# Bias added by VectorE, states summed with a repeated operand, a mean moved and taps scaled on three engines, in an audio tower layer on eight cores

## The chip, the cores and the metric

The kernel runs on the 8 cores of one Trainium2 chip. Each core computes its own part of the output, and no core waits for another. The time is that of the slowest core, in device microseconds (us).

## What is computed

The input x has 4 sequences of 750 positions with 64 channels. The reference, cut to what matters here:

```python
w_eff = cos(phases) * w_real - sin(phases) * w_imag          # (64, 64, 16)
h = conv1d(x, w_eff)                                         # 16 taps, 735 positions remain
n = layernorm(h)
q, k, v = split(n @ Wqkv + bqkv, 3)
M[i, j] = 0.99 ** (i - j) if i >= j else 0
h = h + ((q @ k.T) / 8 * M) @ v                              # linear attention
h = h + block(layernorm(h))    # rmsnorm, rope, softmax attention, 8 experts with top 2
```

The layernorm of the second part takes out the mean over the channels of h, so the kernel never needs h itself there but h without its mean, and the mean apart for the output.

## The kernel before

Two cores share a sequence: a core takes every second position as its own and holds the other positions beside them, since the attention needs all keys. The 128 partitions are two sides of 64 channels: the side OWN (partitions 0 to 63) and the side OTHER. The free dimension has W = 384 positions, worked in two halves of 192, each of PER_HALF = 3 chunks of 64.

There is no scheduler. Each engine has a program written out by hand, and the engines meet at semaphores; within an engine the order of the code is the order of the work. PSUM has 8 banks, `bank(n)`, whose use is also laid out by hand. The names that are needed below:

- SP issues the input transfers in one queue: the phases, x for the first half, the last half of the taps (`taps_in[2]`, for the pairs 4 to 7), x for the second half, the constants `norm_t`, the bias and `q_decay_t`. Later constants and weights follow when `conv_done` and `qk_done` allow it. ACT issues the first two quarters of the taps.
- `w_conv` are the effective taps, in 8 pairs. ACT scales the real part by the cosine (`scale_real`), and DVE adds the imaginary part times the sine, one instruction each for a pair. Between the sine and the later functions ACT loads a table.
- `convolve` on PE: four matmuls for each pair in all, two for each half of the positions. `center(n)`, `variance(n)` and the ACT instructions between them make the layernorm of half n; `first_norm` on DVE writes `xn1`.
- `linear_qk(n)` makes q and k with channels on partitions; `take_q` on DVE and a bias step on DVE or ACT evict them as `q_lin` and `k_lin`. `linear_kv(n)` makes k and v with tokens on partitions, as `k_tok` and `v_tok` (v times `k_decay`, which is 0.99 to the power of minus the position, with its mean over the channels in the 65th column). `add_bias(n)` puts the bias of k and v into the bank ahead of it, as a matmul of a tile with two rows of ones (`first_row`) with the bias in a high and a low part (`bias_parts`).
- `local_scores(n)` and `mask_p` treat the positions inside a chunk, `states(n)` sum k times v over the chunks ahead of a chunk, `linear_out(n)` puts both together in bank n, on top of the centered h that `add_cent1` placed there.
- `means(n)` makes the mean over the channels of h and of the linear attention as one row in bank 7; ACT copies it to `base`.
- After a normalisation (`xn2`) come projections, rope (`turned`, `rot`), the spread of its results by head (`rot_hi`, `rot_lo`), and their evictions `q_t` on ACT and `k_t` on DVE. `raw_scores` are the first scores of the softmax attention; their maximum is taken by DVE (`neg_max`).
- `keep_clock(count)` issues matmuls of a tile of zeros, `idle`, whose results nobody reads.

PE's program in this part, before:

```python
            center(1)
            linear_qk(0)
            variance(1)
            linear_kv(0)
            add_bias(1)
            local_scores(0)
            linear_qk(1)
            linear_kv(1)
            states(0)
            local_scores(1)
```

In the profile a float32 matmul has two records, so a line shows twice as many of them as the program has matmuls. Line numbers of the kernel before: convolve L857, center L866, variance L871, add_bias L876, linear_qk L882, linear_kv L891, local_scores L900, states L912, means L944 to L951, the projections L998 and L1002.

## Time and profile before

| what | value |
|---|---|
| time, median of 3 runs | 73.65 us (73.26 to 74.8) |
| profiled execution | 73.39 us |
| its span on the slowest core (core 5) | 71.6 us |
| spans of the 8 cores | 70.9 to 71.6 us |
| PE busy | 65.1 us, 91% |
| DVE busy | 39.0 us, 54% |
| ACT busy | 35.9 us, 50% |
| GpSimd (POOL) busy | 8.5 us, 12% |
| chain that ended last, by engine | PE 74%, DVE 10%, ACT 6%, DMA 4% |

The span runs from the first to the last instruction of a core; what the profiled execution's time has beyond it lies around it. Busy time of PE says little by itself, since matmuls are pipelined and the ends of their records are modelled. A timeline row has the start in us, the busy time in us, the engine, the line, the operation, output and inputs, their shapes, the number of instructions that were merged and, in brackets, how long the engine had been idle and which instruction released it. PEld is the weight load of PE. In names of tiles the numbers are left out: `xn` stands for xn1 and xn2.

### The profile page before, as it was taken

To read this page: it belongs to the slowest core of one execution; us is meant where nothing else is said; L and a number is where in the kernel's file an instruction comes from. 1 tells how busy PE (TensorE), PEld (TensorE's weight loads), DVE (VectorE), ACT (ScalarE), POOL (GpSimd) and SP (SyncE) were. 2 spreads that over 40 slices of the span, in tenths; PEclk is the share of its full clock that TensorE was granted. 3 is DMA by queue.
4 is the path that set the end of the run, shared out by engine and by line. 5 is a ranking of instruction groups with operands and counts; after the bars stand their busy time and mean duration, and the time that the engine had idled before them with its cause. 6 is when DMAs were issued, how large, how long until landed. Compare 5 with 4: busy or idle time off the path is not lost.

```text
span 71.6 us, 1456 instructions; the slowest of 8 cores (70.9 to 71.6 us)
## 1 busy us (share of the span) xinstructions
PE 65.1 (91%) x552; PEld 39.4 (55%) x552; DVE 39.0 (54%) x112; ACT 35.9 (50%) x89; POOL 8.5 (12%) x25
## 2 busy tenths in 40 slices
PE   3999699999999999998989999899999999999900
PEld 1334576558777749635557777666646553424300
DVE  4262855128640035999999851054478079896020
ACT  0629813536512296685035847828799992400020
POOL 6400000000008940000222420000000000000000
PEclk9999999999999999999999999999999999999999
DMA  0998602850039930000000000000000000000002
GB/s 0 157 206 226 200 15 40 320 218 0 0 68 313 388 141 0 0 9 0 0 0 0 0 9 0 0 0 0 0 0 9 0 0 0 0 0 0 0 0 53
DMA packets 1752, 4.25 MB, mean 59 GB/s; under 512 B 337, under 2 KB 914, under 8 KB 1746
## 3 DMA queue, kind: packets, MB, share of 16 engines
q1 hardware_dynamic: 1458, 3.90, 18.1%
q10 hardware_dynamic: 288, 0.26, 1.3%
q8 instruction: 4, 0.07, 0.4%
q14 instruction: 2, 0.02, 0.1%
HBM read 4.07 MB, written 0.09 MB: 58 GB/s over the span
## 4 chain that ended last, share of the span: by engine, by line
PE 74%; DVE 10%; ACT 6%; DMA 4%; issue 1%; DVEq 0%
PE psum L857 7%; PE psum L1218 7%; PE psum L1238 6%; PE psum L1247 5%; DVE neg_max L706 5%; PE psum L1063 5%; PE psum L1080 4%; DMA conv_t<-in_conv_c 4%; DVE k_t L695 3%; PE psum L891 2%; PE psum L900 2%; PE psum L998 2%; PE psum L912 2%; ACT L398 2%; PE psum L1066 2%; PE psum L866 2%
## 5 line engine op out<-in xcount | busy, mean ns | idle before, releaser
L516 ACT ACTIVATE probs<-psum 128x768 f32<-128x768 f32 x8 | 6.2, 809 | 3.7 <-PE psum L1063 2.0
L846 PE MATMUL psum<-idle 128*128 128x512 bf16 x17 | 6.7, 543 | 1.2 <-DVE idle L566 1.2
L706 DVE TENSOR_REDUCE neg_max<-psum 128x1 f32<-128x768 f32 (+2 forms) x8 | 7.1, 952 | 0.1
L857 PE MATMUL psum<-x_in,w_conv 128*64 128x192 f32 x64 | 6.4, 344 | 0.6 <-DVE w_conv L603 0.6
L857 PEld LDWEIGHTS psum<-x_in,w_conv 128*64 128x64 f32 x64 | 4.5, 143 | 2.8 <-DVE w_conv L603 0.9
L824 DVE TENSOR_TENSOR hid<-psum,hid 128x368 f32<-128x368 f32 x12 | 5.5, 529 | 0.1
L553 ACT ACTIVATE hid<-psum 128x368 f32<-128x368 f32 x12 | 4.7, 476 | 1.4 <-PE psum L1218 1.4
L1063 PE MATMUL psum<-q_t,k_t 128*128 128x256 f32 (+1 forms) x20 | 5.1, 360 | 0.3 <-DVE neg_max L706 0.3
L1218 PE MATMUL psum<-flat,w_t 64*128 64x112 f32 (+5 forms) x48 | 5.3, 399 | 0.0
L1035 PE MATMUL psum<-k_t,q_t 128*128 128x512 f32 (+1 forms) x16 | 4.8, 401 | 0.4 <-DVE k_t L695 0.4
L1238 PE MATMUL psum<-routed,w_t 64*128 64x368 f32 (+1 forms) x32 | 4.6, 494 | 0.0
L846 PEld LDWEIGHTS psum<-idle 128*128 128x128 bf16 x17 | 2.0, 126 | 4.3 <-issue 2.8
L1247 PE MATMUL psum<-hid,w_t 128*64 128x368 f32 x24 | 3.9, 476 | 0.0
L1063 PEld LDWEIGHTS psum<-q_t,k_t 128*128 128x128 f32 x20 | 3.4, 194 | 0.9 <-issue 0.6
L562 ACT ACTIVATE odd_sum<-psum 64x368 f32<-64x368 f32 x1 | 0.5, 474 | 6.4 <-PE psum L1247 6.4
L350 POOL MEMSET q_t<- 64x1536 f32 x1 | 1.4, 1372 | 19.1 <-DVE p_lin L630 19.1
L1035 PEld LDWEIGHTS psum<-k_t,q_t 128*128 128x128 f32 x16 | 2.8, 195 | 1.3 <-issue 0.6
L1218 PEld LDWEIGHTS psum<-flat,w_t 64*128 64x128 f32 (+1 forms) x48 | 2.4, 158 | 1.9 <-issue 0.9
L818 DVE TENSOR_TENSOR routed<-psum,flat 128x368 f32<-128x368 f32 x4 | 2.1, 539 | 2.5 <-PE psum L1226 2.5
L672 DVE SCALAR_TENSOR_TENSOR xn<-psum,attn_t,rsn 128x192 f32<-128x192 f32 x2 | 0.8, 418 | 4.7 <-ACT rsn L438 4.7
L1037 PE MATMUL psum<-neg_q,eye_b 128*128 128x256 bf16 x12 | 3.3, 283 | 0.0
L1080 PE MATMUL psum<-probs,v_aug 128*32 128x112 f32 (+2 forms) x80 | 3.1, 289 | 0.2 <-ACT probs L516 0.2
(173 smaller groups left out, 119.9 us busy)
## 6 DMA issues: line engine op xcount, KB each, us to landing
attn_t<-in_attn_c SPq DMA_DIRECT2D x1, 993.0 KB, 5.8
w_t<-in_w SPq DMA_DIRECT2D x1, 768.0 KB, 6.9
out_t<-in_out_c SPq DMA_DIRECT2D x1, 424.0 KB, 5.3
w_t<-in_w SPq DMA_DIRECT2D x1, 384.0 KB, 7.4
norm_t<-in_norm_c SPq DMA_DIRECT2D x1, 292.0 KB, 7.0
conv_t<-in_conv_c ACTq DMA_DIRECT2D x2, 128.0 KB, 4.2
conv_t<-in_conv_c SPq DMA_DIRECT2D x1, 256.0 KB, 5.6
x_in<-in_x_first SPq DMA_DIRECT2D x1, 200.0 KB, 4.5
```

The lines of the kernel that those rows point to most:

```text
L516: nc.scalar.activation(probs[:, some, g], bank(first, first + 2).rearrange("p a t -> p (a t)")[:, 0:768], ACT.Exp).then_inc(probs_ready, 1)
L553: nc.scalar.activation(hid[:, m], bank(GATE_BANKS[m // 2][m % 2])[:, 0:USED], ACT.Silu).then_inc(silu_ready, 1)
L706: nc.vector.tensor_reduce(neg_max[:, i, heads[0]:heads[-1] + 1], src.rearrange("p (h t) -> p h t", t=w), AX.X, ALU.max, negate=True).then_ ...
L824: nc.vector.tensor_tensor(hid[:, m], bank(UP_BANKS[m // 2][m % 2])[:, 0:USED], hid[:, m], ALU.mult)\
L846: nc.tensor.matmul(bank(n), idle[:, 0:128], idle[:], start=True, stop=True)
L857: last = nc.tensor.matmul(bank(n)[SIDES[s], 0:HALF], w_conv[:, j, :], x_in[n][:, s, j:j + HALF], start=(j == 0), stop=(j == PAIRS - 1))
L1035: nc.tensor.matmul(place, q_t[:, hh, 128 * i:128 * i + 128], keys, start=True, stop=not diag)
L1063: last = nc.tensor.matmul(place, k_t[:, g, m, s, :], q_t[:, 2 * g:2 * g + 2, t0:t0 + w], start=True, stop=not diag)
L1080: last = nc.tensor.matmul(bank(2 - some // 2)[HG * hh:HG * hh + HG, t0:t0 + used], v_aug[:, s, m, g, :], probs[:, some, g, at + w * of_two ...
L1218: last = nc.tensor.matmul(bank(GATE_BANKS[j][k])[at, tokens], w13_t[side, 128 * m + at.start:128 * m + at.stop], flat[side, tokens], start ...
L1238: last = nc.tensor.matmul(bank(UP_BANKS[j][k])[at, 0:USED], w13_t[side, 128 * m + at.start:128 * m + at.stop], routed[side, expert // 2], ...
L1247: done = nc.tensor.matmul(bank(1)[side, 0:USED], w2_t[:, m, :], hid[:, m], start=(m == 1), stop=j == JOBS - 1)
```

## The change

1. The bias of k and v comes as a tile with the same row in all 128 partitions. GpSimd multiplies its v part by `k_decay` once (`late_bias`). DVE evicts k with the bias added (`take_k`, which ACT did before without a bias), and v chunk by chunk as v times `k_decay` plus `late_bias`. Both `add_bias` matmuls, `first_row` and `bias_parts` are gone, and each matmul of `linear_kv` starts its own sum.
2. `k_lin` of the first half is made by ACT in one instruction, between the copies of the second half and its logarithm; before, DVE made it in two.
3. `states` multiplies the keys of a chunk once with that chunk's v, repeated for all later chunks by a stride of zero, in place of one matmul for each pair of chunks.
4. The matmul that puts the mean of h into bank 7 moves from the start of `means(0)` to behind the spread matmuls; a matmul of `idle` opens the bank instead. ACT copies the mean after the `q_t` evictions, and the raw scores that use bank 7 wait for it. The filler matmuls at `stacks` go from 4 to 1.
5. The pairs 4 and 5 of the taps are scaled by GpSimd. ACT scales 0 to 3 ahead of its table load and 6 and 7 after it.

```diff
+POOL_PAIRS = (4, 5)
-IDLE = {"start": 11, "sq2": 0, "xn2": 0, "rot": 0, "stacks": 4, "yn": 1, "x3": 1}
+IDLE = {"start": 11, "sq2": 0, "xn2": 0, "rot": 0, "stacks": 1, "yn": 1, "x3": 1}
...
-            sp.dma_start(bias_t[:], bias_row).then_inc(bias_in, 16)
+            sp.dma_start(bias_t[:], bias_c).then_inc(bias_in, 16)
...
             pool.wait_ge(pool_made, 2)
+            pool.wait_ge(sines, 1)
+            pool.wait_ge(taps_in[2], 16)
+            for pair in POOL_PAIRS:
+                nc.gpsimd.tensor_scalar(taps[:, pair // 2, 0, pair % 2], taps[:, pair // 2, 0, pair % 2], trig[:, 0, pair:pair + 1],
+                                        None, ALU.mult).then_inc(pool_scaled, 1)
+            pool.wait_ge(norm_in, 16)
+            pool.wait_ge(v_centered, 2)
+            nc.gpsimd.tensor_tensor(late_bias[:], bias_t[:, C:].unsqueeze(1).broadcast_to([128, NCH, C + 1]),
+                                    part["k_decay"].unsqueeze(2).broadcast_to([128, NCH, C + 1]), ALU.mult)\
+              .then_inc(late_bias_made, 1)
...
             act.wait_ge(sines, 1)
-            scale_real(0)
+            for pair in range(POOL_PAIRS[0]):
+                scale_real(pair)
             nc.scalar.preload_act_table_set("natural_log_exp_and_others")
-            for n in range(1, PAIRS // 2):
-                scale_real(n)
+            for pair in range(POOL_PAIRS[-1] + 1, PAIRS):
+                scale_real(pair)
...
                 nc.scalar.activation(cent1[:, half(n)], bank(2 + n)[:, 0:HALF], ACT.Copy).then_inc(cent1_ready, 1)
+                if n:
+                    act.wait_ge(qk_done, 1)
+                    nc.scalar.activation(k_place(0), k_bank(), ACT.Identity, bias=part["lin_b"][OTHER]).then_inc(k_lin_ready, 1)
...
+            def take_k(n):
+
+                v.wait_ge(kv_done, n + 1)
+                v.wait_ge(v_centered, 2)
+                nc.vector.tensor_tensor(k_tok[:, chunks(n)], key_chunks(n)[:, :, 0:C],
+                                        bias_t[:, 0:C].unsqueeze(1).broadcast_to([128, PER_HALF, C]), ALU.add)\
+                  .then_inc(k_tok_ready, 1)
...
-                v.wait_ge(k_tok_ready, n + 1)
-                nc.vector.tensor_tensor(v_tok[:, chunks(n)], key_chunks(n)[:, :, C:],
-                                        part["k_decay"][:, chunks(n)].unsqueeze(2).broadcast_to([128, PER_HALF, C + 1]),
-                                        ALU.mult).then_inc(v_tok_ready, 1)
+                v.wait_ge(late_bias_made, 1)
+                for c in range(PER_HALF):
+                    at = PER_HALF * n + c
+                    nc.vector.scalar_tensor_tensor(out=v_tok[:, at], in0=key_chunks(n)[:, c, C:],
+                                                   scalar=part["k_decay"][:, at:at + 1], in1=late_bias[:, at],
+                                                   op0=ALU.mult, op1=ALU.add).then_inc(v_tok_ready, 1)
...
-                for c in range(PER_HALF - n):
-                    for b in range(c + 1):
-                        last = nc.tensor.matmul(bank(2 + n)[0:64, (C + 1) * c:(C + 1) * (c + 1)], k_tok[:, first + b, :],
-                                                v_tok[:, first + b, :], start=(b == 0), stop=(b == c))
+                pe.wait_ge(v_tok_ready, PER_HALF * (n + 1))
+                first, count = PER_HALF * n, PER_HALF - n
+                for b in range(count):
+                    later = bank(2 + n)[0:64, (C + 1) * b:(C + 1) * count].rearrange("p (c n) -> p c n", n=C + 1)
+                    last = nc.tensor.matmul(later, k_tok[:, first + b, :],
+                                            v_tok[:, first + b].unsqueeze(1).broadcast_to([128, count - b, C + 1]),
+                                            start=(b == 0), stop=(b == count - 1))
...
                 if n == 0:
-                    nc.tensor.matmul(bank(7)[0:1, 0:W], part["average"][:, 0:1], h[:], start=True, stop=False)
+                    nc.tensor.matmul(bank(7)[0:1, 0:W], idle[:, 0:1], idle[:, 0:W], start=True, stop=False)
...
+            def mean_of_h():
+
+                nc.tensor.matmul(bank(7)[0:1, 0:W], part["average"][:, 0:1], h[:], start=False, stop=True).then_inc(mean_done, 1)
...
-            pe.wait_ge(consts_made, CONSTS_MADE)
-            pe.wait_ge(v_centered, 2)
-            pe.wait_ge(bias_made, 2)
-            add_bias(0)
             center(1)
             linear_qk(0)
             variance(1)
+            pe.wait_ge(v_centered, 2)
             linear_kv(0)
-            add_bias(1)
             local_scores(0)
...
+                if 7 in raw_banks(n):
+                    pe.wait_ge(mean_ready, 1)
...
+            mean_of_h()
             pe.wait_ge(v_ready, 2)
-            pe.wait_ge(mean_ready, 1)
             keep_clock(IDLE["stacks"], 6)
```

PE, from the last three pairs of the second convolution to the states of the first half, before:

```order
L857 MATMUL psum<-x_in,w_conv 64x192 x6
L876 MATMUL psum<-bias_parts,first_row 128x388
L866 MATMUL psum<-h,norm_t 128x192
L882 MATMUL psum<-xn,norm_t 128x192 x2
L871 MATMUL psum<-sq,norm_t 128x192
L891 MATMUL psum<-norm_t,xn 64x129 x6
L876 MATMUL psum<-bias_parts,first_row 128x388
L900 MATMUL psum<-q_lin,k_lin 128x128 x3
L882 MATMUL psum<-xn,norm_t 128x192 x2
L891 MATMUL psum<-norm_t,xn 64x129 x6
L912 MATMUL psum<-v_tok,k_tok 64x65 x6
```

and the same place now:

```order
L860 MATMUL psum<-x_in,w_conv 64x192 x6
L869 MATMUL psum<-h,norm_t 128x192
L881 MATMUL psum<-xn,norm_t 128x192 x2
L874 MATMUL psum<-sq,norm_t 128x192
L890 MATMUL psum<-norm_t,xn 64x129 x6
L899 MATMUL psum<-q_lin,k_lin 128x128 x3
L881 MATMUL psum<-xn,norm_t 128x192 x2
L890 MATMUL psum<-norm_t,xn 64x129 x6
L911 MATMUL psum<-v_tok,k_tok 64x195
L911 MATMUL psum<-v_tok,k_tok 64x130
L911 MATMUL psum<-v_tok,k_tok 64x65
```

The two bias matmuls are gone, the rest keeps its order, and six matmuls of 65 columns have become three of 195, 130 and 65.

DVE, from the first normalisation of half 0 to the mask of half 1, before:

```order
L609 TENSOR_TENSOR xn<-psum,rs 128x192
L615 SCALAR_TENSOR_TENSOR q_lin<-psum,norm_t,q_decay_t 64x384
L660 TENSOR_SCALAR k_lin<-psum,norm_t 64x3x64 x2
L609 TENSOR_TENSOR xn<-psum,rs 128x192
L623 TENSOR_TENSOR v_tok<-psum,norm_t 128x195
L615 SCALAR_TENSOR_TENSOR q_lin<-psum,norm_t,q_decay_t 64x384
L630 TENSOR_TENSOR p_lin<-psum,norm_t 128x384
L623 TENSOR_TENSOR v_tok<-psum,norm_t 128x195
L630 TENSOR_TENSOR p_lin<-psum,norm_t 128x384
```

and now:

```order
L612 TENSOR_TENSOR xn<-psum,rs 128x192
L618 SCALAR_TENSOR_TENSOR q_lin<-psum,norm_t,q_decay_t 64x384
L612 TENSOR_TENSOR xn<-psum,rs 128x192
L627 TENSOR_TENSOR k_tok<-psum,bias_t 128x192
L636 SCALAR_TENSOR_TENSOR v_tok<-psum,norm_t,late_bias 128x65 x3
L618 SCALAR_TENSOR_TENSOR q_lin<-psum,norm_t,q_decay_t 64x384
L643 TENSOR_TENSOR p_lin<-psum,norm_t 128x384
L627 TENSOR_TENSOR k_tok<-psum,bias_t 128x192
L636 SCALAR_TENSOR_TENSOR v_tok<-psum,norm_t,late_bias 128x65 x3
L643 TENSOR_TENSOR p_lin<-psum,norm_t 128x384
```

k_lin has left DVE, k_tok has come to it, and each v_tok is three instructions where it was one.

GpSimd at the start of the program, before:

```order
L345 MEMSET v_aug 128x384
L347 MEMSET k_t 64x1536 [waits pool_made]
L350 MEMSET q_t 64x1536 [waits p_masked,pool_made]
L352 MEMSET v_aug 128x12 [waits pool_made]
L354 MEMSET base 64x384 [waits pool_made]
```

and now:

```order
L342 MEMSET v_aug 128x384
L344 MEMSET k_t 64x1536 [waits pool_made]
L349 ISA
L349 TENSOR_SCALAR conv_t<-conv_t 128x64 [waits taps2_in,sines,pool_made]
L349 TENSOR_SCALAR conv_t<-conv_t 128x64
L353 TENSOR_TENSOR late_bias<-bias_t,norm_t 128x390 [waits v_centered,norm_in]
L357 MEMSET q_t 64x1536 [waits p_masked]
L359 MEMSET v_aug 128x12 [waits pool_made]
L361 MEMSET base 64x384 [waits pool_made]
```

Two scalings and one product stand where GpSimd only waited for the masks.

## Rows read from the trace of the kernel before

**Rows 1.** Spans and granted clock by core.

```profile
core 5: 71.6 us, clock 1.000
core 7: 71.4 us, clock 1.000
```

**Rows 2.** Timeline of core 5, the start of the program.

```profile
1.64 0.43 SPq L328 DMA_DIRECT2D conv_t<-in_conv_c  x1
...
5.77 1.28 ACT L398 ACT_TABLE_LOAD   x1
...
7.07 1.54 ACT L393 ACTIVATE conv_t<-conv_t 128x64 f32<-128x64 f32 x6
7.51 1.44 DVE L603 SCALAR_TENSOR_TENSOR w_conv<-conv_t 128x64 f32<-128x64 f32 x6 [1.37 <-ACT conv_t L393]
...
7.85 2.83 PE L857 MATMUL psum<-x_in,w_conv 128*64 128x192 f32 x32 [0.56 <-DVE w_conv L603]
9.64 0.22 DVE L638 TENSOR_REDUCE v_sum<-norm_t 128x1 f32<-128x64 f32 x1 [0.69 <-DMA norm_t<-in_norm_c]
```

**Rows 3.** DMA issues of core 5: size, us from issue to landing.

```profile
conv_t<-in_conv_c SPq DMA_DIRECT2D x1, 256.0 KB, 5.6
```

**Rows 4.** Timeline of core 7, the last taps.

```profile
7.51 1.06 ACT L393 ACTIVATE conv_t<-conv_t 128x64 f32<-128x64 f32 x4 [0.29 <-DMA conv_t<-in_conv_c]
...
8.29 1.83 PEld L857 LDWEIGHTS psum<-x_in,w_conv 128*64 128x64 f32 x24 [0.36 <-DVE w_conv L603]
```

**Rows 5.** Timeline of core 5, GpSimd's operations with two inputs.

```profile
36.92 0.20 POOL L373 TENSOR_TENSOR max_parts<-neg_max,max_parts 128x2 bf16<-128x2 f32 x1
...
40.68 1.00 POOL L378 TENSOR_TENSOR base<-cent,x 64x384 f32<-64x384 f32 x1
```

**Rows 6.** Chain that ended last, core 5: start, length, what.

```profile
10.68 0.52 PE psum L866 x2
...
14.04 0.34 ACT h L405
...
16.87 0.37 PE psum L876
17.24 0.75 PE psum L900 x5
...
19.23 0.84 PE psum L912 x12
...
22.34 0.49 PE psum L912 x6
...
25.58 0.74 PE psum L944 x2
...
26.96 1.50 PE psum L998 x8
```

**Rows 7.** Timeline of core 5, 13.9 to 26.1 us.

```profile
13.92 0.44 PE L876 MATMUL psum<-bias_parts,first_row 128*128 128x388 f32 x1
...
16.16 0.42 ACT L411 ACTIVATE rs<-psum,eps 128x192 f32<-128x192 f32 x1 [0.56 <-PE psum L871]
...
17.02 0.36 DVE L609 TENSOR_TENSOR xn<-psum,rs 128x192 f32<-128x192 f32 x1
17.34 0.36 DVE L623 TENSOR_TENSOR v_tok<-psum,norm_t 128x195 f32<-128x195 f32 x1
...
18.48 0.61 DVE L615 SCALAR_TENSOR_TENSOR q_lin<-psum,norm_t,q_decay_t 64x384 f32<-64x384 f32 x1 [0.78 <-PE psum L882]
...
26.03 0.42 DVE L672 SCALAR_TENSOR_TENSOR xn<-psum,attn_t,rsn 128x192 f32<-128x192 f32 x1 [4.50 <-ACT rsn L438]
```

**Rows 8.** Timeline of core 5, between the spread matmuls and the raw scores.

```profile
30.36 0.48 ACT L463 ACTIVATE base<-psum 1x384 f32<-1x384 f32 x1
...
30.98 1.02 PE L846 MATMUL psum<-idle 128*128 128x512 bf16 x4
31.06 1.94 DVE L695 CAST k_t<-psum 64x768 fp32r<-64x768 f32 x2
```

104 lines of the change are left out of this document (38 added, 66 removed).

## The prediction

> **What bounds the kernel now.** I read the spans of the cores first, then the chain of work that ended last, then the timelines of the engines beside it. The eight cores run the same program on their own data and end within 0.7 us; the slowest sets the time, core 5 with a span of 71.6 us, and core 7 has 71.4 us [rows 1]. Clock 1.000 in both says that TensorE was granted its full clock. The profiled execution took 73.39 us, so 1.8 us lie outside the span.
>
> In the chain from 10.7 us to the eviction of the keys, what the reader is to see is that the rows follow one another without gaps and are PE rows: in this stretch a matmul that is taken off PE is worth its time, unless PE then waits for ACT or DVE [rows 6]. Before that stretch it is different. PE has no work between the second and the third pair of taps: ACT loads a table from 5.77 us for 1.28 us, scales six pairs from 7.07 us, DVE makes `w_conv` from 7.51 us, and PE goes on at 7.85 us [rows 2]. And on core 7 a transfer is in this place: ACT waits for the third part of the taps until 7.51 us and PE starts on pair 4 at 8.29 us, 0.78 us behind the landing [rows 4].
>
> **The change part by part.**
>
> *Taps on three engines.* ACT now scales pairs 0 to 3 ahead of its table load, GpSimd pairs 4 and 5, ACT 6 and 7 behind it. One scaling follows the other in 0.24 us (six end 1.54 us after the first began, each 0.33 us long), a product on DVE likewise (six in 1.44 us), and PE needs 2.83 / 8 = 0.354 us for a pair [rows 2]. Pairs 2 and 3 are ready before 7 us, when PE is through with the first two. The table load then ends near 7.6 us, pair 6 is scaled by 7.95 us and its `w_conv` ready near 8.3 us; PE wants it later than that in all cases below. What decides is pair 4: it needs the third part of the taps, which on core 5 was issued at 1.64 us and landed 5.6 us later, at 7.24 us [rows 2, 3]. The trace has no scaling by GpSimd. Its nearest rows are a two-input operation on 2 columns, 0.20 us, and one on 384 columns, 1.00 us [rows 5]; between them 64 columns would take 0.20 + 62 x 0.80 / 382 = 0.33 us. The operation has one input, so the range is 0.20 to 0.33 us from these rows, and I take 0.3 us, nearer to the upper row because it has the tensor operands in it. So pair 4 can start on PE at landing + 0.3 + 0.11 (signal to DVE, as 7.07 + 0.33 to 7.51) + 0.28 + 0.06 = landing + 0.75 to 0.8 us. On core 5 that is 8.0 us; before, PE reached pair 4 at 7.85 + 2 x 0.354 = 8.56 us. Gain on core 5: 0.5 us. On core 7 it is 7.5 + 0.8 = 8.3 us, and before it was 8.29 us: gain 0. The constants' transfer landed at 9.6 us on core 5 [rows 2], and PE would ask for it at 10.6 - 0.5 = 10.1 us, so it does not take the gain back. What matters is the slowest core after the change, and there I count nothing for this part on core 7.
>
> *The wider bias transfer.* 128 rows in place of one, behind the constants in the same queue. Nothing on the chain reads it before linear_kv(0); v_centered comes after four short DVE steps that begin at 9.6 us [rows 2], some 4 us ahead of the first normalisation. Cost 0; it would have to land 3 us late to be seen. The product that makes `late_bias` on GpSimd is 390 columns with two inputs, about the 1.00 us of [rows 5], and has from about 11 us to 17.4 us.
>
> *The two bias matmuls.* The first one began at 13.92 us and took 0.37 to 0.44 us, but PE had to wait for the copy of h by ACT, 14.04 to 14.38 us, before center(1) anyway [rows 6, 7]. Its removal gives 0. The second stood on the chain at 16.87 us for 0.37 us [rows 6]. What follows it, local_scores(0), waits for k_lin and q_lin. k_lin(0) is now one ACT instruction of about 0.6 us, from the end of linear_qk(0) near 15.6 us: ready at 16.2 us, in time for 16.87 us. Queued behind it on ACT is the logarithm of the second half, which started at 16.16 us [rows 7]: delayed by 0 to 0.05 us. The normalised second half was ready at 17.02 + 0.36 = 17.38 us [rows 7]; linear_qk(1) would now begin at 16.87 + 0.75 = 17.62 us, 0.2 us later than that. Gain 0.37 us, cover 0.2 us.
>
> *k_tok and v_tok on DVE.* Behind xn1(1) come k_tok (192 columns, 0.36 us like v_tok now) and three products of 65 columns. For one of them the rows bound 0.24 us (the distance of the `w_conv` products) to 0.36 us (195 columns from PSUM); I take 0.25 us, since 65 columns are nearest to the 64 of `w_conv` [rows 2, 7]. v_tok(0) is ready at 17.38 + 0.36 + 3 x 0.25 = 18.5 us, and at 18.8 us by the upper bound. States(0) would start at 19.23 - 0.37 = 18.86 us. So it is hidden with 0.1 to 0.35 us to spare. take_q(1) moves from 18.48 us to the same 18.5 us [rows 7], its reader local_scores(1) stands behind the states. The second half has more room: states(1) came at 22.34 us [rows 6].
>
> *States with a repeated operand.* 12 records of 65 columns took 0.84 us, 0.070 us each [rows 6]; now there are six, twice 195, 130 and 65 columns: the same 780 columns. What a record of a given width costs: 384 columns took 0.74 / 2 = 0.37 us. The line through both is 0.009 us + 0.94 ns per column, which gives 0.79 us. For states(1) six records took 0.49 us; four with 390 columns give 0.40 us. Gain 0.05 + 0.09 = 0.14 us. The bounds: the pair of center(0), 192 columns, took 0.52 us [rows 6]; with 0.26 us for each 195 and the line for the rest, states(0) would be 0.08 us slower than now; if the fixed share of a small record is larger than the line says, the two groups win 0.3 us. The Trainium skill, page "TensorE: Matmul & The Clock Gate", section "Back-to-back issue gap", puts a stream's gap at columns over 2.4 GHz plus some 2.5 ns, so by it merging saves only that small term for each record, 0.02 us in all; the row of 0.070 us for 65 columns is over twice the 30 ns of that rule, so in size the trace does not agree; that columns and not their number of matmuls set the cost it shows too.
>
> *Mean of h moved.* In means(0) the two records of 0.74 us stood ahead of the other small ones; xn2 of the first half was ready at 26.03 + 0.42 = 26.45 us and the projections began at 26.96 us in the chain [rows 6, 7]. Now one bfloat16 matmul of 384 columns opens the bank. Four of 512 columns took 1.02 us [rows 8], so it costs 384 / 512 x 0.25 = 0.19 us. PE is free 0.55 us earlier and then waits for xn2: it wins 26.96 - 26.5 = 0.4 to 0.45 us, I take 0.4. From there DVE's turn and rot follow the projections, and all shift by the same. The mean comes back behind the spread matmuls as 0.74 us of PE time, together with one filler in place of four: 0.74 + 0.25 = 1.0 us, as long as the 1.02 us before, and it lies beside the first k_t eviction, 1.94 / 2 us [rows 6, 8]. Cost 0. ACT's copy of the mean (0.48 us) moves from in front of the q_t copies, where it ended 0.2 us before them, to behind them; its reader is the fourth raw score, about 1 us later than the copy's end.
>
> **The sum.** 0.37 + 0.14 + 0.4 = 0.9 us on every core, plus 0.5 us on core 5 alone. Core 5: 71.6 - 1.4 = 70.2 us. Core 7: 71.4 - 0.9 = 70.5 us, now the slowest. So the span shrinks by 1.1 us and the profiled time becomes 73.39 - 1.1 = 72.3 us. The median of the three runs, 73.65 us, is 0.26 us above the profiled one; by it the same sum gives 72.5 us. I forecast 72.3 us. A difference of 2% (1.5 us) is about what a measurement of this kernel can tell from no change, and the forecast lies just inside it.
>
> **The rivals.**
>
> *All cores get the front gain.* If the transfers land as early as on core 5 or earlier, or GpSimd's 0.2 us holds, the slowest core has 0.9 + 0.5 us, and the upper bound of the states adds 0.15: 73.39 - 1.5 = 71.8 to 71.9 us. For it speaks that landings differ from run to run; against it that of two slow cores one shows no room.
>
> *GpSimd is late with pairs 4 and 5.* Both run one after the other behind the landing. On core 7 the first convolution ends at 7.5 + 2P + 0.45 + 3 x 0.354 = 9.0 + 2P, before at 8.29 + 1.42 = 9.7 us. Up to P = 0.35 us nothing is lost; P = 0.6 us loses 0.5 us, and the time is 73.0 us. A mechanism for it: DVE makes `w_conv` of the pairs before at that moment, reading two SBUF tensors, and if both engines wait for one another P grows. No row before shows GpSimd at such work with DVE beside it. The Trainium skill, "GPSIMD Engine Reference", section "Specifications", has it so: GpSimd's SBUF interfaces are shared with VectorE, with contention against instructions that have two SBUF inputs; no run shown so far can say.
>
> *Slower than before.* The same place with another size: from P = 0.85 us the loss 2P - 0.7 is over the 0.9 us won elsewhere, and at P = 1.2 us the time is 73.39 - 0.9 + 1.7 = 74.2 us. To be 2% slower, P must be over 1.5 us, longer than the 1.00 us that 384 columns with two inputs take [rows 5].
>
> *DVE becomes the bound at the states.* If one v_tok product takes 0.36 us and k_lin on ACT pushes the logarithm further than 0.05 us, states(0) starts up to 0.3 us late and the sum is 0.6 to 0.7 us: 72.7 us.
>
> **How the numbers follow.** Forecast case 0.45; front gain on all cores 0.23; GpSimd late 0.15; DVE the bound 0.1; slower 0.07. Faster by over 2% is the second case and a third of the first: 0.39. Slower by over 2% is a part of the last: 0.04. Within 2%: 0.57. The range of 8 in 10 goes from 71.5 us (the front case with the best bounds) to 73.3 us (GpSimd late, with the median's 0.26 us on it).
>
> **What would show it.** Right: no row for the bias matmuls; PE on the third pair before 7.1 us on core 5 and on pair 4 at landing + 0.8 us on late cores; GpSimd's scalings of 0.2 to 0.35 us; local_scores(0) straight behind linear_kv(0); states(0) without a wait for v_tok, 0.8 us long; projections starting on xn2's release; PE's stretch between the spread matmuls and the first raw score as before. Wrong: a wait of DVE for GpSimd behind pair 3, a wait of PE for v_tok or q_lin, states records over 0.26 us, a raw score that waits for the mean, or a granted clock below 1 behind the spread, where three fillers are gone.

## The result, and the profile after

| | before | after |
|---|---|---|
| median, 15 runs of each | 73.59 us (73.11 to 74.96) | 72.94 us (72.56 to 73.4) |
| ratio to before, 95% interval | | 0.9926 (0.99 to 0.9951) |
| span of the slowest core, profiled execution | 71.6 us (core 5) | 71.2 us (core 4) |

By the medians the changed kernel is 0.65 us faster, by the ratio 0.54 us: half or less of the 1.3 us that the forecast took off the median before. Three of the 15 runs of before (74.79 to 74.96 us) lie over 1.5% above its fastest; they count in this median and not in the ratio, and no ratio or mean below counts such a run. The forecast of 72.3 us was 0.64 us too low; the time lies in its range and within 2% of before.

The slowest core in the profile after:

```profile
core 4: 71.2 us, clock 1.000
```

The slowest core was core 5 [rows 1] and is now core 4. So the same core cannot be compared; what can is a stretch between two events that every core has. I cut each span in three: from its start to `center(0)`, from there to the first eviction of the keys (`k_t`), and the rest. The starts of the rows of the timelines give, for the eight cores:

| stretch | before | after |
|---|---|---|
| `center(0)` begins, core 0 to 7 | 10.27 9.96 10.13 10.52 9.91 10.61 10.00 10.40 | 10.47 9.91 10.38 10.23 10.91 10.46 10.74 10.03 |
| its mean, its latest | 10.22, 10.61 us | 10.39, 10.91 us |
| `center(0)` to `k_t` | 20.45 to 20.47 us | 19.73 to 19.76 us |
| `k_t` to the end | 40.51 to 40.57 us | 40.48 to 40.59 us |

The middle lost 0.71 us in the mean (0.69 to 0.74 us by core), the end nothing. The front came out later by 0.17 us in the mean and by 0.30 us for the latest core: 0.30 - 0.71 = -0.41 us, beside 71.6 to 71.2 us. Everything that is left of the story lies in the first two rows of this table.

**The front.** Timeline of core 4 after: start, busy time, engine, operation, in brackets the idle time and who ended it.

```profile
1.64 0.43 SPq L325 DMA_DIRECT2D conv_t<-in_conv_c  x1
...
5.78 1.28 ACT L404 ACT_TABLE_LOAD   x1
7.71 0.59 ACT L398 ACTIVATE conv_t<-conv_t 128x64 f32<-128x64 f32 x2 [0.65 <-DMA conv_t<-in_conv_c]
7.89 0.87 POOL L349 TENSOR_SCALAR conv_t<-conv_t 128x64 f32<-128x64 f32 x2 [5.30 <-DMA conv_t<-in_conv_c]
8.44 1.03 DVE L606 SCALAR_TENSOR_TENSOR w_conv<-conv_t 128x64 f32<-128x64 f32 x4 [2.34 <-POOL conv_t L349]
...
8.78 2.21 PE L860 MATMUL psum<-x_in,w_conv 128*64 128x192 f32 x24 [1.71 <-DVE w_conv L606]
...
10.91 0.59 PE L869 MATMUL psum<-h,norm_t 128*128 128x192 f32 x2
```

ACT and GpSimd wait here for the same transfer. ACT starts at 7.71 us, GpSimd at 7.89 us. The first `w_conv` of the last four comes at 8.44 us, so pair 4 reaches PE at 8.78 us, 1.1 us behind the landing; with ACT as the scaler it was 0.78 us [rows 4]. PE sits idle for 1.71 us before it. The chain that ended last runs through this place; on core 5 before it ran through ACT's table load at 5.77 us instead [rows 2]. The chain after, on core 4:

```profile
1.64 6.04 DMA conv_t<-in_conv_c
7.89 0.46 POOL conv_t L349
8.44 0.30 DVE w_conv L606
8.78 2.21 PE psum L860 x24
...
19.25 0.81 PE psum L911 x6
...
22.33 0.48 PE psum L911 x4
```

The chain before, on core 5, begins with the phases, a small transfer:

```profile
0.75 2.83 DMA conv_t<-in_conv_c
```

It landed at 3.6 us, later than on any other core of that execution, and everything up to the table load follows from it. So the slowest core before was not late by the third taps part, and the slowest core after is.

The length of the scaling, in the groups of core 4 (count, busy us, mean ns of one, idle before):

```profile
L349 POOL TENSOR_SCALAR conv_t<-conv_t 128x64 f32<-128x64 f32 x2 | 0.9, 446 | 5.3 <-DMA conv_t<-in_conv_c 5.3
L398 ACT ACTIVATE conv_t<-conv_t 128x64 f32<-128x64 f32 x6 | 1.7, 340 | 0.7 <-DMA conv_t<-in_conv_c 0.6
L606 DVE SCALAR_TENSOR_TENSOR w_conv<-conv_t 128x64 f32<-128x64 f32 x8 | 1.9, 281 | 3.2 <-POOL conv_t L349 2.3 <-ACT conv_t L398 0.8
```

446 ns on GpSimd against 340 ns on ACT; the two other cores whose group I read, 0 and 6, have 443 and 445 ns. The distance from the landing of the third taps part to `center(0)` shows what it does on all eight: 3.2 to 3.3 us on every core after (mean 3.22 us). Before, it was 2.93 to 2.98 us on the cores 0, 3 and 7, where the landing had the last word, and up to 3.49 us where ACT's six scalings had it (mean 3.15 us). So the change helped where ACT had the last word and cost 0.27 us where the transfer had it, and the slowest core after is one where the transfer is late.

**The middle.** Timeline of core 4 after, the bias, k_lin and the states:

```profile
15.98 0.58 ACT L419 ACTIVATE k_lin<-psum,norm_t 64x384 f32<-64x384 f32 x1
16.35 0.88 PE L890 MATMUL psum<-norm_t,xn 64*64 64x129 f32 x12
...
17.16 0.93 PE L899 MATMUL psum<-q_lin,k_lin 64*128 64x128 f32 x6
...
17.71 0.35 DVE L627 TENSOR_TENSOR k_tok<-psum,bias_t 128x192 f32<-128x192 f32 x1
...
17.98 0.66 DVE L636 SCALAR_TENSOR_TENSOR v_tok<-psum,norm_t,late_bias 128x65 f32<-128x65 f32 x3
...
19.18 0.88 PE L911 MATMUL psum<-v_tok,k_tok 128*64 128x195 f32 x6
```

`local_scores(0)` follows `linear_kv(0)` at once, with no bias matmul between. v_tok(0) is complete at 18.64 us, 0.5 us ahead of the states. The states take 0.81 and 0.48 us in the chain above, where they took 0.84 and 0.49 us [rows 6]. And the same timeline at the second normalisation and at the raw scores:

```profile
25.49 0.32 PE L944 MATMUL psum<-idle 128*1 128x384 bf16 x1
...
26.01 0.42 DVE L675 SCALAR_TENSOR_TENSOR xn<-psum,attn_t,rsn 128x192 f32<-128x192 f32 x1 [4.49 <-ACT rsn L443]
...
26.48 1.27 PEld L994 LDWEIGHTS psum<-xn,attn_t 128*128 128x128 f32 x8 [0.21 <-DVE xn L675]
...
30.53 0.81 PE L955 MATMUL psum<-h,norm_t 128*1 128x384 f32 x2
30.65 1.94 DVE L698 CAST k_t<-psum 64x768 fp32r<-64x768 f32 x2
...
31.77 0.58 PE L1033 MATMUL psum<-k_t,q_t 128*128 128x512 f32 x2 [0.43 <-DVE k_t L698]
...
32.37 0.48 ACT L472 ACTIVATE base<-psum 1x384 f32<-1x384 f32 x1
```

The projections start on the release by xn2, 0.05 us after its end, where they stood 0.5 us behind it before [rows 6, 7]. The mean of h is back at 30.53 us, beside the eviction of k_t, and the raw scores wait for k_t and not for it.

### The profile page after: what moved, and what is told of

Read it like the earlier page. It is cut to its first block, busy times and chain, and to the rows that moved or that the text cites. A ratio compares the mean times of both kernels' runs of the same rounds, so it can differ in the third digit from the quotient of the medians.

```text
span 71.2 us, 1428 instructions; the slowest of 8 cores (70.2 to 71.2 us)
## 1 busy us (share of the span) xinstructions
PE 62.5 (88%) x538; PEld 38.4 (54%) x540; DVE 36.9 (52%) x110; ACT 35.5 (50%) x86; POOL 10.2 (14%) x28
## 4 chain that ended last, share of the span: by engine, by line
PE 69%; DVE 10%; DMA 8%; ACT 4%; issue 2%; SPq 1%; POOL 1%; POOLq 0%; DVEq 0%; ACTq 0%
DMA conv_t<-in_conv_c 8%; PE psum L1216 7%; PE psum L860 6%; PE psum L1236 6%; PE psum L1245 5%; DVE neg_max L709 5%; PE psum L1061 5%; PE psum L1078 4%; DVE k_t L698 3%; PE psum L899 2%; PE psum L890 2%; PE psum L994 2%; PE psum L911 2%; PE psum L1064 2%; PE psum L869 2%
## 5 line engine op out<-in xcount | busy, mean ns | idle before, releaser
L849 PE MATMUL psum<-idle 128*128 128x512 bf16 x12 | 4.6, 552 | 1.2 <-DVE idle L571 1.2
L606 DVE SCALAR_TENSOR_TENSOR w_conv<-conv_t 128x64 f32<-128x64 f32 x8 | 1.9, 281 | 3.2 <-POOL conv_t L349 2.3
```

The lines of the kernel that those rows point to most:

```text
L849: nc.tensor.matmul(bank(n), idle[:, 0:128], idle[:], start=True, stop=True)
```

## The experiments

All edits are against the kernel after, except where said. In the first four the question is the front, in the next four the middle, and the last four look for a better front. The first four share one set of runs of before (73.55 us), the next four one run (73.76 us, so they are read from their profiles), the last four another set (73.60 us). Every run also lists the spans of its eight cores; their means stand in a table behind the last experiment.

### The taps as before

```diff
-            for pair in range(POOL_PAIRS[0]):
+            for pair in range(2):
                 scale_real(pair)
             nc.scalar.preload_act_table_set("natural_log_exp_and_others")
-            for pair in range(POOL_PAIRS[-1] + 1, PAIRS):
+            for pair in range(2, PAIRS):
                 scale_real(pair)
```

and GpSimd's two scalings are gone.

> The changed kernel with the taps scaled as before (all on ACT, table load after pairs 0 and 1); everything else as changed. Theory (GpSimd is late: it begins 0.2 us after the landing and takes 0.46 us, so pair 4 is on PE 1.1 us after the landing against 0.78 us with ACT): cores with a late landing win 0.3 us against the changed kernel, the ratio to before is that of the middle of the program alone, 0.7 of 73.5 us, about 0.990. Rival (the middle was mis-sized and GpSimd does no harm, its cores would wait for the transfer anyway): ratio as the changed kernel, 0.9926, or above.

Measured: 72.72 us, ratio 0.9893 (0.9845 to 0.9942). `center(0)` begins at 10.23 us in the mean and at 10.79 us at the latest; from there to `k_t` it is 19.75 us as after. In its core 7 the landing binds:

```profile
6.62 3.78 PE L852 MATMUL psum<-x_in,w_conv 128*64 128x192 f32 x40 [0.54 <-DMA x_in<-in_x_first]
6.78 1.70 ACT L393 ACTIVATE conv_t<-conv_t 128x64 f32<-128x64 f32 x6 [0.42 <-DMA conv_t<-in_conv_c]
...
10.33 0.59 PE L861 MATMUL psum<-h,norm_t 128*128 128x192 f32 x2
```

The third part landed at 7.44 us, and `center(0)` is 2.89 us behind it, not 3.2. The median is 0.2 us lower without the new taps than with them, but the intervals of the two ratios overlap (0.99 to 0.9951 with them), so the times alone leave the sign open. The spans of the cores do not: over all cores and runs they are 70.66 us in the mean with the new taps and 70.41 us without them. In this kernel's slowest core, core 3, it is again ACT that has the last word: its table load ends at 7.22 us, and its six scalings follow without a stop.

### The kernel before with the new taps

The other direction: the kernel before, with the scaling on three engines and nothing else of the change.

```diff
+            for pair in POOL_PAIRS:
+                nc.gpsimd.tensor_scalar(taps[...], taps[...], trig[:, 0, pair:pair + 1], None, ALU.mult)...
```

> The kernel before with the taps change alone (GpSimd pairs 4 and 5, ACT the others around the table load). Theory: on cores with a late landing 0.3 us slower than before, on early ones equal or 0.3 us faster; as the slowest core counts, ratio 1.002 to 1.004. Rival (my prediction's own term: gain up to 0.5 us on cores like core 5, 0 on the others): ratio 0.996 to 1.000.

Measured: 73.60 us, ratio 1.0022 (0.9994 to 1.0051); `center(0)` to `k_t` 20.45 us as before. By this interval the taps win 0.05 us at most and cost up to 0.4 us; the spans of the cores are 71.32 us in the mean, against 71.19 us before, so they cost. With this run and the one above, both halves of the change stand by themselves: 0.9893 x 1.0022 = 0.9915, beside the 0.9926 measured for both. All the gain is in the middle.

### ACT scales four pairs ahead of its table load, and the rest behind it

The taps as on ACT alone, but with the order that the change gave the table load; this parts the order from GpSimd.

```diff
-            for pair in range(POOL_PAIRS[0]):
+            for pair in range(4):
...
-            for pair in range(POOL_PAIRS[-1] + 1, PAIRS):
+            for pair in range(4, PAIRS):
```

> The changed kernel without GpSimd in the taps: ACT scales pairs 0 to 3, loads its table, scales 4 to 7. Theory: pair 4 starts on PE at the later of landing + 0.78 us and end of the table load + 0.8 us; both end near 7.1 to 8.2 us, so center(0) comes 0.2 to 0.3 us earlier than in the changed kernel and the ratio is 0.988 to 0.990. Rival (the order of the table load is what matters, not the engine): as the changed kernel.

Measured: 73.54 us, ratio 0.9991 (0.9959 to 1.0024). Both numbers of the expectation missed: the kernel is slower than the changed one. Core 5 shows why:

```profile
6.46 0.59 ACT L393 ACTIVATE conv_t<-conv_t 128x64 f32<-128x64 f32 x2 [1.35 <-DMA conv_t<-in_conv_c]
...
7.06 1.28 ACT L399 ACT_TABLE_LOAD   x1
...
8.35 1.06 ACT L393 ACTIVATE conv_t<-conv_t 128x64 f32<-128x64 f32 x4
...
9.14 2.18 PE L852 MATMUL psum<-x_in,w_conv 128*64 128x192 f32 x24 [1.02 <-DVE w_conv L598]
```

ACT is in order. The pairs 2 and 3 wait until 6.46 us for the second taps part, and the table load, which needs nothing, waits behind them: it ends at 8.34 us, and pair 4 comes to PE at 9.14 us although its taps had landed at 6.74 us. Over the cores the load ends at 7.33 to 8.34 us, where it ended at 6.35 to 7.05 us before. The rule of the expectation, load's end + 0.8 us, holds here (8.34 and 9.14 us); what does not follow from it is a gain of 0.2 to 0.3 us. Load's end + 0.8 us is earlier than landing + 1.1 us only where the load ends less than 0.3 us behind the landing, and here it ends 1.6 us behind. In the kernel after the load also ends late, 7.06 to 8.19 us, but there it is covered, because only the pairs 6 and 7 are behind it.

### DVE scales the pairs 4 and 5

Everything as after, except for the engine of the two scalings.

```diff
-                nc.gpsimd.tensor_scalar(taps[...], taps[...], trig[:, 0, pair:pair + 1], None, ALU.mult)...
+                        nc.vector.tensor_scalar(taps[...], taps[...], trig[:, 0, pair:pair + 1], None, ALU.mult)...
```

> The changed kernel with pairs 4 and 5 scaled by DVE, which has nothing else to do then, in place of GpSimd. Theory: pair 4 is ready for PE at landing + 0.2 (two scalings) + 0.25 + 0.3 + 0.1, about 0.7 us, 0.4 us earlier than with GpSimd on every core; time 0.3 to 0.4 us below the changed kernel, ratio to before 0.987 to 0.989. Rival (PE's first convolution would wait for something else, such as the constants' transfer at 9.1 to 10.0 us): not more than 0.1 us below.

Measured: 72.63 us, ratio 0.9893 (0.9852 to 0.9935); `center(0)` in the mean at 10.07 us, and 3.0 us behind the landing in the mean, against 3.22 us with GpSimd. That is about half of the 0.4 us that the theory gave. On the cores 1, 2 and 7 the table load ends only at 8.1 to 8.2 us, and on 1 and 7 PE now waits for pair 6 behind it, 0.16 and 0.29 us. Core 7:

```profile
6.80 1.28 ACT L399 ACT_TABLE_LOAD   x1
...
8.89 1.52 PE L859 MATMUL psum<-x_in,w_conv 128*64 128x192 f32 x16 [0.29 <-DVE w_conv L605]
```

So GpSimd was the first hindrance, and the late table load the next one behind it.

### The states as before

```diff
-                for b in range(count):
-                    later = bank(2 + n)[...].rearrange("p (c n) -> p c n", n=C + 1)
-                    last = nc.tensor.matmul(later, k_tok[:, first + b, :], v_tok[:, first + b]...broadcast_to(...))
+                for c in range(PER_HALF - n):
+                    for b in range(c + 1):
+                        last = nc.tensor.matmul(bank(2 + n)[...], k_tok[:, first + b, :], v_tok[:, first + b, :], ...)
```

> The changed kernel with the states summed as before (six and three matmuls of 65 columns). From center(0) to the first k_t eviction the changed kernel takes 19.75 us, before 20.45 us. My prediction's term: 0.14 us longer, 19.89 us. Rival, from the changed kernel's trace (records of equal total width cost the same, states(0) 0.82 us against 0.84 us): 19.77 to 19.80 us.

Measured: 73.38 us in one run; `center(0)` to `k_t` 19.78 to 19.79 us on all cores, against 19.73 to 19.76 us. By the means over the cores (19.784 and 19.745 us) the repeated operand is worth 0.04 us. Timeline of core 4:

```profile
19.57 0.91 PE L911 MATMUL psum<-v_tok,k_tok 128*64 128x65 f32 x12
...
22.68 0.56 PE L911 MATMUL psum<-v_tok,k_tok 128*64 128x65 f32 x6
```

The next matmul of PE starts at 20.41 and at 23.17 us: 0.84 us for half 0, where it is 0.82 us after (19.18 to 20.00 us), and 0.49 us for half 1, where it is 0.48 us after.

### The mean of h back in its place

```diff
-                    nc.tensor.matmul(bank(7)[0:1, 0:W], idle[:, 0:1], idle[:, 0:W], start=True, stop=False)
+                    nc.tensor.matmul(bank(7)[0:1, 0:W], part["average"][:, 0:1], h[:], start=True, stop=False)
```

and the idle matmul stands where the mean was.

> The changed kernel with the mean of h back at the start of means(0) and the matmul of zeros behind the spread instead. If the projections then wait for PE again, the stretch from center(0) to k_t is 0.4 us longer, 20.15 us; if it was something else that brought them forward, 19.75 us.

Measured: 73.62 us in one run; `center(0)` to `k_t` 20.13 us (20.12 to 20.15), 0.39 us more than after. Core 4:

```profile
25.51 0.81 PE L944 MATMUL psum<-h,norm_t 128*1 128x384 f32 x2
...
26.89 1.57 PE L994 MATMUL psum<-xn,attn_t 128*128 128x192 f32 x8
```

xn2 ends at 26.46 us, much as after, and the projections start 0.43 us behind it, not 0.05 us.

### Matmuls in the places of the bias

Two matmuls of a tile of zeros, as wide as the bias matmuls (388 columns) and in their places; nobody reads them.

```diff
+            nc.tensor.matmul(bank(6)[:, 0:388], zero_row[:, 0:128], zero_row[:], start=True, stop=True)
             center(1)
...
             linear_kv(0)
+            nc.tensor.matmul(bank(7)[:, 0:388], zero_row[:, 0:128], zero_row[:], start=True, stop=True)
             local_scores(0)
```

> The changed kernel with two matmuls of a tile of zeros, of the size of the old bias matmuls, at both old places; the bias is still added by DVE. If the second one's PE time is all that the removal won, the stretch is 0.37 us longer, 20.12 us. If the 0.06 us by which h of the second half now comes later is due to PE having nothing queued behind the convolution, the copy of h starts 3.42 us behind center(0) again and not 3.48 us, and the stretch is 20.06 us.

Measured: 73.59 us in one run; `center(0)` to `k_t` 20.09 to 20.11 us, 0.35 us more than after. Core 4, where `center(0)` began at 10.30 us:

```profile
13.62 0.44 PE L967 MATMUL psum<-zero_row 128*128 128x388 f32 x1
13.79 0.33 ACT L414 ACTIVATE h<-psum 128x192 f32<-128x192 f32 x1 [0.32 <-PE psum L862]
...
16.55 0.44 PE L973 MATMUL psum<-zero_row 128*128 128x388 f32 x1
16.93 0.82 PE L901 MATMUL psum<-q_lin,k_lin 64*128 64x128 f32 x5
```

The second one costs 0.38 us of PE, the first nothing. But something else stays: ACT copies the second half of h at 13.79 us, 3.49 us behind `center(0)`. After it is 3.48 to 3.49 us too, and before it was 3.42 to 3.43 us. The 0.06 us by which this copy comes later in the changed kernel do not come from PE standing idle in the place of the first bias matmul; with a matmul in that place they stay.

### A wait on ACT moved

The change gave ACT a wait for the constants (`norm_in`) ahead of the copy of h, since k_lin reads one of them. The copy then has two semaphores to wait for. Here the wait stands at k_lin itself:

```diff
-                if n:
-                    act.wait_ge(norm_in, 16)
...
                 if n:
+                    act.wait_ge(norm_in, 16)
                     act.wait_ge(qk_done, 1)
```

> The changed kernel with ACT's wait for the constants moved from ahead of the copy of h of the second half to ahead of k_lin. If the second wait on that copy costs the 0.06 us, the copy starts 3.42 us behind center(0) as before the change, and the stretch to k_t is 19.69 us. Rival (PE's empty queue): 3.48 us and 19.75 us.

Measured: 73.17 us in one run; the copy is 3.42 to 3.43 us behind `center(0)` again, and the stretch to `k_t` falls to 19.69 to 19.72 us. Core 4, where `center(0)` began at 10.65 us:

```profile
14.08 0.33 ACT L411 ACTIVATE h<-psum 128x192 f32<-128x192 f32 x1 [0.27 <-PE psum L859]
```

The constants had landed over 4 us earlier, so this is not a wait for data: the second semaphore ahead of that instruction costs 0.06 us by itself. It stood on the chain, since `center(1)` waits for this copy; of the 0.06 us, 0.04 us arrive at `k_t` (19.705 us in the mean, against 19.745 us). By the means over the cores the four parts of the middle are 0.349 (bias) + 0.386 (mean) + 0.039 (states) - 0.040 (the wait) = 0.734 us, beside 0.710 us measured for all of them together (20.455 - 19.745 us).

### DVE scales four pairs

With the table load ahead of all that waits for the second and third taps parts: ACT scales 0 and 1, loads the table, scales 6 and 7; DVE scales 2 to 5. The wait of the experiment above is moved too, here and in the three that follow.

```diff
-POOL_PAIRS = (4, 5)
+POOL_PAIRS = (2, 3, 4, 5)
...
+                if 2 * n in POOL_PAIRS:
+                    for pair in (2 * n, 2 * n + 1):
+                        nc.vector.tensor_scalar(taps[...], taps[...], trig[:, 0, pair:pair + 1], None, ALU.mult)...
```

> The changed kernel with the real parts of pairs 2 to 5 scaled by DVE, ACT's table load behind pairs 0 and 1 as in the kernel before, ACT scaling 6 and 7, no GpSimd in the taps; and ACT's wait for the constants moved behind the copy of h. Theory (table load hidden behind the second part's landing, pair 4 on PE 0.65 to 0.7 us behind the third part's landing): center(0) 2.9 us behind that landing on every core, against 3.2 us in the changed kernel; with 0.05 us from the wait the ratio to before is 0.986 to 0.989. Rival (the slowest core is set by how late the transfers land, whatever scales them): ratio as e1, 0.9893.

Measured: 72.30 us (six runs), ratio 0.9818 (0.9778 to 0.9857), below the 0.986 to 0.989 that was expected. Core 7:

```profile
4.91 1.28 ACT L399 ACT_TABLE_LOAD   x1
...
7.67 0.59 ACT L393 ACTIVATE conv_t<-conv_t 128x64 f32<-128x64 f32 x2 [1.48 <-DMA conv_t<-in_conv_c]
7.67 0.42 DVE L596 TENSOR_SCALAR conv_t<-conv_t 128x64 f32<-128x64 f32 x2 [0.74 <-DMA conv_t<-in_conv_c]
8.00 0.86 DVE L604 SCALAR_TENSOR_TENSOR w_conv<-conv_t 128x64 f32<-128x64 f32 x4
...
8.33 2.17 PE L858 MATMUL psum<-x_in,w_conv 128*64 128x192 f32 x24 [0.68 <-DVE w_conv L604]
```

DVE starts with ACT at 7.67 us and has both pairs scaled in 0.42 us. Pair 4 is on PE 0.7 us behind the landing. `center(0)` follows the landing by 2.83 us in the mean; with GpSimd it was 3.22 us. The distance came as expected (2.9 us), but it was subtracted from too short a one: 3.22 - 2.83 = 0.39 us and 0.04 us from the wait make 0.43 us, where 0.3 and 0.05 us were counted, and the mean span fell by 0.46 us (70.66 to 70.20 us).

### The late part split in two

What is left is the transfer itself. The third taps part becomes two, and the pairs 4 and 5 come first. Once they are the third transfer on ACT's queue, once they stay in SP's queue, each on top of the kernel with four pairs on DVE:

```diff
-            sp.dma_start(conv_t[:, taps_at(2)], conv_c[:, taps_at(2)]).then_inc(taps_in[2], 16)
+            sp.dma_start(conv_t[:, taps_at(3)], conv_c[:, taps_at(3)]).then_inc(taps_in[3], 16)
...
-            for n in range(2):
+            for n in range(3):
```

> As e9, with the third part of the taps in two transfers: pairs 4 and 5 from ACT's queue behind its two, pairs 6 and 7 from SP's queue in the old place. Theory: the transfers are bound by what the 16 engines move, and pairs 4 and 5 then need 128 KB less ahead of them: they land 0.4 to 0.6 us earlier, ratio 0.980 to 0.985. Rival (the first x, which shares the engines, lands as much later, or the constants at 9.1 to 10.0 us hold center(0)): ratio as e9.

```diff
             sp.dma_start(conv_t[:, taps_at(2)], conv_c[:, taps_at(2)]).then_inc(taps_in[2], 16)
+            sp.dma_start(conv_t[:, taps_at(3)], conv_c[:, taps_at(3)]).then_inc(taps_in[3], 16)
```

> As e10, with both parts in SP's queue, pairs 4 and 5 first. Theory: pairs 4 and 5 land 0.4 us earlier than as one transfer, the constants 0.1 to 0.4 us later by one more issue of 0.43 us; ratio between e9 and e10. Rival: the constants' landing becomes the bound of center(0), ratio above e9.

Measured: on ACT's queue 72.61 us, ratio 0.986 (0.9819 to 0.99); on SP's queue 72.16 us, ratio 0.9806 (0.9766 to 0.9845). Both intervals overlap that of the kernel unsplit (0.9778 to 0.9857); the spans of the cores part the three: 70.36 us in the mean on ACT's queue, 70.20 us unsplit, 69.99 us on SP's queue, the fastest of all and below the place between the others that was expected. The first missed its mechanism: the pairs 4 and 5 were to come 0.4 to 0.6 us earlier. On all eight cores DVE begins with them behind ACT's start on the pairs 6 and 7. Core 1:

```profile
7.69 0.59 ACT L393 ACTIVATE conv_t<-conv_t 128x64 f32<-128x64 f32 x2 [1.22 <-DMA conv_t<-in_conv_c]
7.92 0.42 DVE L596 TENSOR_SCALAR conv_t<-conv_t 128x64 f32<-128x64 f32 x2 [0.60 <-DMA conv_t<-in_conv_c]
```

The part in ACT's queue landed at 7.9 us, behind the one in SP's queue. So a third transfer in ACT's queue does not go ahead of SP's transfers; the two parts come 0.2 us apart. The Trainium skill, "DMA: Bandwidth & Descriptors", section "Queues, rings and completion order", has each DMA engine take turns between its queues packet by packet, and the trace agrees. In SP's queue the pairs 4 and 5 come first, and on core 6 the taps are early enough that another transfer is the last:

```profile
5.68 3.66 PE L859 MATMUL psum<-x_in,w_conv 128*64 128x192 f32 x40
...
6.48 0.41 DVE L597 TENSOR_SCALAR conv_t<-conv_t 128x64 f32<-128x64 f32 x2
...
9.57 0.59 PE L868 MATMUL psum<-h,norm_t 128*128 128x192 f32 x2 [0.23 <-DMA norm_t<-in_norm_c]
```

PE goes through the pairs without a long stop until 9.34 us, ACT copies h at 8.74 us, and `center(0)` then waits another 0.23 us, until 9.57 us, for the constants. `center(0)` begins at 9.75 us in the mean and at 10.13 us at the latest.

### The split without DVE

The control for the split: ACT alone scales, as in the first experiment, with the part on ACT's queue.

> The changed kernel with the taps scaled on ACT alone as before (e1), the wait for the constants moved, and the transfers as in e10. ACT scales six pairs behind its table load one after the other, so PE starts pair 2 near 7.2 to 7.9 us and is bound by ACT: ratio 0.987 to 0.989, 0.3 us above e10. Rival (the landing is all that counts): as e10.

Measured: 72.75 us, ratio 0.988 (0.9841 to 0.9918); `center(0)` at 10.32 us in the mean, 10.92 us at the latest, no better than unsplit (10.23 and 10.79 us). It is 0.14 us above the split with DVE, where 0.3 us was expected, and the intervals of the two overlap.

The spans of the cores, in us, over all runs that count in the ratios:

| kernel | runs | mean of all cores | mean of the slowest core |
|---|---|---|---|
| before | 21 | 71.19 | 71.72 |
| after | 15 | 70.66 | 71.13 |
| the taps as before | 6 | 70.41 | 70.93 |
| before with the new taps | 12 | 71.32 | 71.85 |
| ACT scales four first | 11 | 70.96 | 71.68 |
| DVE scales 4 and 5 | 6 | 70.34 | 70.88 |
| DVE scales four pairs | 6 | 70.20 | 70.53 |
| late part split, ACT's queue | 6 | 70.36 | 70.82 |
| late part split, SP's queue | 6 | 69.99 | 70.40 |
| the split without DVE | 6 | 70.53 | 70.95 |

The means of all cores are good to some 0.05 us (the spread between runs, over the root of their number). From before to after the mean core gained 0.53 us. The middle gave 0.71 us, so the front took 0.18 us back, as in the two profiled executions (0.17 us). The wider bias transfer, which could have made the taps land later, is not tested by itself; the kernel with it and the taps as before gained 0.78 us (71.19 - 70.41), no less than the middle, so nothing shows a cost of it.

## Why the prediction was wrong, step by step

**The step that failed** is "Taps on three engines", the term of the front: +0.5 us on core 5, 0 on core 7, and so 0 on the slowest core. Measured in the two profiled executions is a loss of 0.30 us on the slowest core. A part of it is chance: the latest landing was at 7.54 us before and at 7.64 us after. With the landings of before, 7.54 us + 3.22 us would put the latest `center(0)` at 10.76 us, 0.15 us behind the 10.61 us of before, and that part is the kernel's. The mean of the slowest core over all runs says the same: 0.12 us lost from before to after (71.13 - 71.72 + 0.71), 0.13 us when the taps are added to the kernel before, 0.20 us won when they are taken out of the kernel after. The ratios point the same way (0.16 and 0.24 us), each within its interval.

- P, the scaling by GpSimd, was taken as 0.3 us with bounds of 0.20 to 0.33 us. It is 0.446 us, over the upper bound. The line went through two operations of another kind, with two inputs, and the 0.33 us that it gave for 64 columns was taken as an upper bound because this one has a single input. That did not hold.
- The sum let GpSimd start with the landing. It starts 0.18 us later than ACT at the same landing (7.89 and 7.71 us on core 4, and the same 0.18 us on one core each of the kernels with the states as before, with the mean back and with matmuls for the bias, where both engines wait for this landing too). No term stood for that at all. Both together, 0.15 + 0.18 = 0.33 us, are the difference between pair 4 at landing + 0.75 to 0.8 us, as forecast, and + 1.1 us, as measured.
- So the gain on core 5's kind of core (landing 7.24 us) was 0.15 us, not 0.5: `center(0)` at 10.46 and 10.47 us after on two cores with this landing, 10.61 us before. On core 7's kind it was a loss of 0.27 us, not 0.
- The sum went by the cores 5 and 7 and left out a third one, whose taps landed later than core 7's, at 7.54 us:

```profile
core 3: 71.5 us, clock 0.991
```

By the terms of the sum this core would have been the slowest after, 71.5 - 0.9 = 70.6 us and not 70.5 us.

What came is the rival "GpSimd is late with pairs 4 and 5", which had a chance of 0.15. Its formula gives a loss on core 7 of 2P - 0.7 = 0.19 us for P = 0.446 us, and 0.37 us with the late start; measured are 0.27 us. But the mechanism that it had for a larger P, DVE reading two SBUF tensors beside it, did not act. DVE is idle during the first scaling and makes `w_conv` of pair 4 beside the second. The two take 0.87 us together, the first one 0.46 us by the chain, so the second is no longer; and `w_conv` took 281 ns in the mean of eight after, of which one or two ran beside GpSimd, and 282 ns before, when GpSimd did nothing. The contention of which the Trainium skill, "GPSIMD Engine Reference", section "Specifications", warns does not show in these rows. GpSimd took 0.446 us for one scaling and DVE 251 ns (the mean of its four on core 7 of the kernel in which it scales four pairs). The Trainium skill, same page, section "Performance versus the Vector engine", has it that an instruction passes two stages of software on GpSimd before it runs, against one on DVE, and is done only when all eight of its cores are. By that rule GpSimd is the slower one for a small operation, and the trace agrees.

**The table load.** The prediction had it end near 7.6 us with pairs 2 and 3 ready before 7 us. That is right in the mean of the cores, but it ends at 7.06 to 8.19 us. In the kernel after this is covered; two experiments show what it costs when it isn't.

**The states** were sized at 0.14 us and are worth 0.04 us. The direction was right and the size under a third. The line through 65 and 384 columns read a fixed share of 9 ns a record into the difference of two widths measured in different places: 8 x 9 ns are half of the 0.14 us. The other half is a step from a row to a line that does not pass through it: the six old records of half 1 took 0.49 us, 0.082 us each, and the line gives 0.070 us each, so 0.07 us of "gain" stood there before anything was merged. The six records that went away brought 0.02 us for half 0, and the two of half 1 0.01 us. The Trainium skill, "TensorE: Matmul & The Clock Gate", section "Back-to-back issue gap", gives columns over 2.4 GHz plus some 2.5 ns for a single matmul and has a stream of small ones take longer; an estimate from its 2.5 ns for each of the eight records is 0.02 us. The measured 0.04 us are nearer to it than to my line, although a record of 65 columns took 0.070 us and not its 30 ns.

**The bias matmuls**: 0.37 us was forecast for the second, nothing for the first. The dummies show 0.35 us on the stretch and 0.38 us on PE's timeline. But the change added a wait on ACT in this place which the prediction didn't cost, 0.06 us at the copy of h and 0.04 us of it on the stretch. Net 0.31 us and not 0.37. It stands in ACT's code (the line that the experiment on the wait moves), not among the lines that I read for the bias.

**The mean of h**: forecast 0.4, measured 0.39 us. The projections start on xn2's release, the mean lies beside the k_t eviction, the granted clock of core 4 stays at 1.000 with three fillers fewer, and the raw score at 31.77 us waits for k_t and not for the copy to `base`, which comes at 32.37 us.

**Hidden work** stayed hidden: k_tok and v_tok end 0.5 us ahead of the states (0.1 to 0.35 was forecast; a v_tok product comes every 0.2 us, not every 0.25), `late_bias` (0.84 us) ends at 11.4 us, nothing on the chain waits for the wider bias transfer, and the logarithm starts right behind k_lin at 16.59 us. That is 5.68 us behind `center(0)`, where it was 5.55 us before (16.16 - 10.61 us): 0.07 us more than the wait on ACT explains, where 0 to 0.05 us was forecast.

In the sum, the forecast had -0.9 us in the middle and nothing at the front of the slowest core, and 0.2 us more from the change of which core is slowest. The middle gave -0.71 us and the front took 0.12 to 0.3 us back: -0.41 to -0.59 us of span, of the 1.1 us that were forecast. The ratio puts the gain in time at 0.54 us, with an interval of 0.36 to 0.74 us (1 - 0.9951 and 1 - 0.99 of 73.59 us).

## What to carry to other kernels

When the slowest core is the one with the latest transfer, all work between that landing and the next matmul counts in full, and a gain on cores with an early landing is worth nothing: look at the distance from landing to use, core by core, on every core that is near the slowest. Put a table load, which waits for nothing, ahead of work that waits for a transfer, and give small work behind the landing to an idle DVE before GpSimd. Cost every semaphore wait that an edit brings to an instruction on the chain, also one that is long satisfied.

## What the runs showed of the hardware

- GpSimd scaled 128x64 float32 by a scalar for each partition in 0.446 us, DVE in 0.25 us (two in 0.42 us), ACT in 0.34 us; GpSimd began 0.18 us after ACT on the same landing (7.89 and 7.71 us), on four cores in four runs.
- A second semaphore ahead of one ACT instruction made it start 0.06 us later, though it had been satisfied over 4 us before.
- A 128 KB transfer put third in ACT's queue landed at 7.9 us, on a core where the one in SP's queue landed at 7.7 us. Issued by SP at 1.64 us ahead of the other half, it was ready on another core before 6.5 us.
